# Three norms on ScalarE, two residual sums on GpSimd, clamps as reductions, a shifted half written by TensorE, and a new order of the steps

**Trace summary.** One profiled execution on the slowest core, in us unless ns is written; L12 is line 12 of the kernel. 1 busy time (PEld: TensorE's weight loads), 2 busy tenths in 40 slices (PEclk: granted clock), 3 DMA queues, 4 the chain that ended last, 5 costly groups with the idle time before them and its releaser, 6 DMA issues.

```text
span 1889.7 us, 50703 instructions
## 1 busy us (share of the span) xinstructions
PE 1642.0 (87%) x18020; PEld 1145.1 (61%) x18020; DVE 1545.3 (82%) x3727; ACT 1301.0 (69%) x4051; POOL 1240.4 (66%) x1612
## 2 busy tenths in 40 slices
PE   1577889899898989999898989989898998988875
PEld 0344656667665666766676666766666676656543
DVE  3576889888898989988897988889898998977463
ACT  1164778687777778677787868777776867767653
POOL 2273867767676777767675776777676876757451
PEclk9788999999999999999999999999999999999877
DMA  3000110111111100101110011111110010111010
GB/s 114 12 21 18 24 28 14 29 28 27 32 33 32 30 21 21 35 24 32 32 33 26 16 34 27 27 32 32 32 30 21 22 35 24 33 26 32 12 26 23
DMA packets 58131, 54.47 MB, mean 29 GB/s; under 512 B 7538, under 2 KB 42780, under 8 KB 57756
## 3 DMA queue, kind: packets, MB, share of 16 engines
q1 hardware_dynamic: 57884, 51.25, 10.4%
HBM read 13.48 MB, written 8.39 MB: 12 GB/s over the span
## 4 chain that ended last, share of the span: by engine, by line
PE 58%; DVE 13%; ACT 10%; POOL 8%; issue 8%; DMA 1%; POOLq 0%; ACTq 0%; DVEq 0%; SPq 0%
PE bank L719 8%; PE bank L746 6%; PE bank L670 5%; PE bank L758 5%; PE bank L774 5%; ACT probs L928 4%; PE bank L785 4%; PE bank L731 4%; PE bank L814 4%; PE bank L825 3%; PE bank L686 3%; POOL qk_rows L1281 3%; POOL qk_rows L1278 3%; PE bank L740 3%; DVE x_res L1007 2%
## 5 line engine op out<-in xcount | busy, mean ns | idle before, releaser
L928 ACT ACTIVATE probs<-bank,s_low 128x128 f32<-128x128 f32 x1024 | 359.3, 383 | 25.5 <-DVE s_low L1157 24.8
L1291 POOL TENSOR_TENSOR probs<-probs,s_rden 128x512 f32<-128x512 f32 x256 | 260.8, 1039 | 137.2 <-DVE s_rden L1166 136.6
L1278 POOL TENSOR_TENSOR qk_rows<-qk_rows,qk_tmp 128x512 f32<-128x512 f32 x256 | 329.6, 1287 | 12.9 <-DVE qk_tmp L1145 11.8
L1281 POOL TENSOR_TENSOR qk_rows<-qk_rows,qk_rnorm 128x512 f32<-128x512 f32 x256 | 271.0, 1059 | 20.1
L719 PE MATMUL bank<-wqkv_sb,h_cols 128*128 128x512 f16 x1152 | 275.7, 384 | 8.3 <-DVE h_cols L1119 3.7
L928 ACT ACTIVATION_READ_ACCUMULATOR probs<-bank,s_low 128x1 f32 x1024 | 229.5, 224 | 0.0
L1157 DVE TENSOR_REDUCE s_low<-bank 128x4 f32<-128x512 f32 x256 | 164.0, 681 | 70.2 <-PE bank L746 70.1
L840 ACT ACTIVATE probs_t<-bank 128x512 f32<-128x512 f32 x256 | 140.3, 596 | 99.9 <-PE bank L758 99.4
L1108 DVE TENSOR_TENSOR room<-bank,const 128x512 f32<-128x512 f32 x256 | 159.5, 683 | 43.3 <-PE bank L670 42.3
L719 PEld LDWEIGHTS bank<-wqkv_sb,h_cols 128*128 128x128 f16 x1152 | 111.2, 99 | 135.9 <-issue 14.3
L1142 DVE TENSOR_TENSOR qk_rows<-bank,rope 128x512 f32<-128x512 f32 x256 | 173.5, 678 | 11.1 <-POOL qk_rows L1281 8.8
(11 more groups left out here) (139 smaller groups left out, 3711.6 us busy)
## 6 DMA issues: line engine op xcount, KB each, us to landing
v_even<-v_rows SPq DMA_DIRECT2D x224, 128.0 KB, 2.3
x_in<-in_L_attn_x SPq DMA_DIRECT2D x16, 256.0 KB, 3.4
kept_rows<-x_in SPq DMA_DIRECT2D x16, 256.0 KB, 2.3
x_back<-kept_rows SPq DMA_DIRECT2D x16, 256.0 KB, 2.8
out<-x_back SPq DMA_DIRECT2D x16, 256.0 KB, 2.8
room<-in_constants SPq DMA_DIRECT2D x1, 1024.0 KB
hidden<-in_L_ffn_wqkv SPq DMA_DIRECT2D x1, 768.0 KB
qk_rows<-in_L_ffn_wqkv SPq DMA_DIRECT2D x1, 768.0 KB
```

What stands on the lines that cost most here:

```text
L928: act.activation(probs[st.l][:, n, :], bank[b[half]][:, c * P:(c + 1) * P], ACT.Exp, bias=s_low[st.l][:, a, n:n + 1], accum_out=s_sum[st.l ...
L1278: pool.tensor_tensor(rows(w), rows(w), qk_tmp[l][:, w, :], ALU.add).then_inc(pool_qk.of(st), 1)
L1281: pool.tensor_tensor(heads64(rows(w)), heads64(rows(w)), qk_rnorm[l][:, a, w * HEADS:(w + 1) * HEADS].unsqueeze(2).to_broadcast([P, HEADS, ...
L1291: pool.tensor_tensor(probs[l][:, mine, :], probs[l][:, mine, :], s_rden[l][:, a, mine].unsqueeze(2).to_broadcast([P, PAIRS, P]), ALU.mult) ...
```

**Old kernel.**

| | us |
|---|---|
| median of 3 runs | 1889.21 (1885.3 to 1892.0) |
| the profiled execution, its own time | 1891.67 |
| its span, first to last instruction | 1889.7 |
| PE busy | 1642.0 (87%) |
| DVE busy | 1545.3 (82%) |
| ACT busy | 1301.0 (69%) |
| POOL busy | 1240.4 (66%) |

**Computes.**

```python
x = x + layernorm(linear_attention(layernorm(x)))        # 16 heads of 8, rope, elu+1, causal, max(den, 1e-6)
x = x + layernorm(local_transformer(layernorm(x)))       # depth 2
# one layer of local_transformer:
h = shift_token(x)                 # second 64 features come from the token before
q, k, v = split(h @ wqkv)          # 8 heads of 64; q, k divided by max(norm, 1e-12), scaled, rotary with xpos
x = x + softmax(8 q k' in windows of 64, own and former) v @ wo
h = shift_token(x); h = layernorm(h) * lg + lb
a, g = split(h @ w1 + b1)
x = x + (a * gelu(g)) @ w2 + b2
```

**Modification.**

- The norms "in", "mid" and "ffn" are applied on ACT: out = Identity(scale * x + bias), with the scale 1/std and the bias -mean/std as columns. DVE makes the negated mean (a reduction over one element), POOL multiplies it by 1/std. "attn" and "out" stay on DVE.
- The two residual sums move from DVE to POOL (steps add_mid and add_out, with places of their own in POOL's queue).
- The clamps (1e-5 added to the variance, the floors of den and of the squared norms) become reductions on DVE over pairs, the second element of each pair being a constant written once.
- `h`: PE writes the second 64 features one column later itself, by matmuls with the identity; the first column is written as zeros. ACT copies and DVE lowers the whole tile in one instruction each.
- The table set of gelu is loaded by hand ahead of the first gelu's waits.
- TIMES, STARTS and HOLD are new: all queues have another order, SP's too.

```diff
 PE, step h:
+pe.matmul(to[DH:P, 0:1], ident[:, DH:P], cst("causal")[:, 0:1], start=True, stop=True)
 for j in range(NT):
-    mm = pe.transpose(to[:, j * P:(j + 1) * P], x_res[st.l][:, j, :], ident)
+    n = min(P, T - 1 - j * P)
+    pe.matmul(to[DH:P, j * P + 1:j * P + 1 + n], x_res[st.l][0:n, j, DH:D], ident[0:n, 0:n], start=True, stop=True)
+    mm = pe.transpose(to[0:DH, j * P:(j + 1) * P], x_res[st.l][:, j, 0:DH], ident)
...
 ACT:
+def normed(st, k, of, to):
+    l = st.l if ln_kinds[k] > 1 else 0
+    act.wait_ge(*pool_rstd[k].at(st))
+    for j in range(NT):
+        act.activation(to(j), of(j), ACT.Identity, bias=ln_nmr[k][l][:, j:j + 1],
+                       scale=ln_rstd[k][l][:, j:j + 1]).then_inc(act_ln[k].of(st), 1)
...
-copy(to[0:DH, 0, :], bank[b[0]][0:DH, :]).then_inc(act_h.of(st), 1)
-copy(to[DH:P, 0, 1:T], bank[b[0]][DH:P, 0:T - 1]).then_inc(act_h.of(st), 1)
+copy(h_cols[st.l][:, 0, :], bank[b[0]][:, :]).then_inc(act_h.of(st), 1)
...
-on_gelu = on_gelu or st.kind == "gelu"
+if not on_gelu and st.kind == "gelu":
+    act.preload_act_table_set("gelu_and_others")
+    on_gelu = True
...
 DVE:
-dve.tensor_scalar(ln_var[k][l][:, :], ln_mv[k][l][:, :, 1], LN_EPS, None, ALU.add)
+dve.tensor_reduce(ln_rstd[k][l][:, :], ln_mv[k][l][:, :, 1:3], AX.X, ALU.add)
+if k in ln_nmr:
+    dve.tensor_reduce(ln_nmr[k][l][:, :], ln_mv[k][l][:, :, 0:1], AX.X, ALU.add, negate=True)
...
-dve.tensor_scalar(of, of, 3.0e38, (NORM_EPS * W_SCALE) ** 2, ALU.min, ALU.max)
+dve.tensor_reduce(qk_ss[st.l][:, st.j % 2, :], of, AX.X, ALU.max)
...
 POOL:
+def add_mid(st):
+    pool.wait_ge(*dve_ln["attn"].at(st))
+    pool.tensor_tensor(x_in[:, :, :], x_in[:, :, :], y_rows[:, :, :], ALU.add).then_inc(pool_xmid.of(st), 1)
...
 SP:
 def load(st):
-    sp.wait_ge(*dve_ln["mid"].at(st, back=1))
+    sp.wait_ge(*act_ln["mid"].at(st, back=1))
 def keep(st):
-    sp.wait_ge(*dve_xmid.at(st))
+    sp.wait_ge(*pool_xmid.at(st))
 def store(st):
-    sp.wait_ge(*dve_out.at(st))
+    sp.wait_ge(*pool_out.at(st))
```

More of the change, by code:

```diff
@@ L140 @@
[L140 to L148, removed]
@@ new lines @@
+        "rope": [[19117, 21242, 22076, 22957], [41018, 42210, 43239, 44970]],
+        "max": [[21946, 22977, 23802, 25207], [43513, 45053, 45539, 46335]],
+        "rden": [[22489, 23456, 24557, 26748], [43652, 45145, 46283, 47408]],
+        "wo": [[23817, 25113, 27959, 29115], [45566, 46809, 48074, 50301]],
+        "sh": [[29349], [50974]],
+        "ln_ffn": [[29524], [51038]],
+        "h2t": [[32653], [53521]],
+        "gate": [[34626, 34695, 34749], [55480, 55481, 56852]],
+        "w2": [[36612], [59419]],
@@ L163 @@
[L163 to L170, removed]
+        "norm_in": [[4188]],
@@ L171 @@
+        "qkt": [[21154, 22654, 23098, 25012], [42856, 42910, 44992, 45445]],
+        "exps": [[22436, 23190, 24219, 25558], [44337, 45049, 45656, 47422]],
+        "pt": [[23177, 24166, 25395, 28105], [44865, 45483, 47213, 49094]],
+        "o": [[23649, 24413, 25984, 28535], [45285, 45888, 47975, 49920]],
+        "shx": [[29376], [50847]],
+        "norm_ffn": [[30894], [53126]],
+        "h2t": [[32334], [53415]],
+        "gelu": [[34406, 34436, 34838], [55346, 55634, 56172]],
     },
     "gpsimd": {
-        "r_in": [[2125]],
@@ L174 @@
[L174 to L183, removed]
@@ L184 @@
-        "r_out": [[57827]],
+        "r_in": [[3421]],
+        "ar": [[5192, 6181, 6262, 9266]],
+        "aden": [[6335, 9424, 11588, 14231]],
+        "expand": [[9255, 10328, 14011, 14667]],
+        "r_attn": [[16346]],
+        "add_mid": [[16848]],
+        "r_mid": [[17432]],
+        "norms": [[18842, 20456, 20972, 23668], [40024, 40650, 43171, 44422]],
+        "normalize": [[19481, 20918, 22392, 23744], [40380, 41072, 43704, 44936]],
+        "pn": [[22629, 23612, 24629, 25752], [43947, 45525, 46189, 47917]],
@@ L185 @@
+        "r_ffn": [[29895], [51024]],
+        "b2": [[29689], [53617]],
+        "r_out": [[60936]],
+        "add_out": [[67247]],
     },
     "sync": {
[L187 to L192, removed]
+        "load": [[3648]],
+        "keep": [[15357]],
+        "bring": [[65318]],
+        "store": [[67667]],
@@ L844, in yt, with norm_in, norm_mid, norm_ffn @@
                     copy(y_cols[:, :], bank[b[0]][:, :]).then_inc(act_yt.of(st), 1)
+                def normed(st, k, of, to):
[4 more added lines that the diff above has]
+                                       scale=ln_rstd[k][l][:, j:j + 1]).then_inc(act_ln[k].of(st), 1)
+                def norm_in(st, b):
+                    act.wait_ge(*pool_xmid.at(st, back=1))
+                    normed(st, "in", lambda j: x_in[:, j, :], lambda j: y_rows[:, j, :])
+                def norm_mid(st, b):
+                    act.wait_ge(*dve_wo.at(Step("wo", 0, NT - 1, st.n), back=NT))
+                    normed(st, "mid", lambda j: x_in[:, j, :], lambda j: x_res[0][:, j, :])
+                def norm_ffn(st, b):
+                    normed(st, "ffn", lambda j: h2_rows[:, j, :], lambda j: h2_rows[:, j, :])
                 def values_linear(st, b):
@@ L1023, in norm_attn @@
                     normed(st, "attn", lambda j: bank[b[0]][:, j * D:(j + 1) * D], lambda j: y_rows[:, j, :])
-                    dve.wait_ge(*dve_ln["attn"].at(st))
-                    dve.tensor_tensor(x_in[:, :, :], x_in[:, :, :], y_rows[:, :, :],
-                                      ALU.add).then_inc(dve_xmid.of(st), 1)
                 def ln_mid(st, b):
-                    dve.wait_ge(*dve_xmid.at(st))
+                    dve.wait_ge(*pool_xmid.at(st))
                     stats(st, "mid", lambda j: x_in[:, j, :])
-                def norm_mid(st, b):
-                    dve.wait_ge(*dve_wo.at(Step("wo", 0, NT - 1, st.n), back=NT))
-                    normed(st, "mid", lambda j: x_in[:, j, :], lambda j: x_res[0][:, j, :])
                 def ln_ffn(st, b):
```

189 lines of the change are left out of this document (100 added, 89 removed), and 32 rows, old and new, of tables (HOLD, TIMES).

**Outcome.** New time over old: 0.9716, so faster.

The changed kernel takes 1835.2 us (median of four runs, 1832.8 to 1839.2) and the kernel before, on the same chip, 1887.8. The ratio is 0.9716, with a 95% interval from 0.9692 to 0.974: faster by 53 us, where the forecast was 1869 in a range of 1850 to 1885, faster by 20. The profiled execution took 1839.2, with a span of 1836.7.

The account below looks back on a forecast made before the run. DVE was taken to bound the stretch from awo to h, PE the rest of the period. Terms sum to -1.5 us a period, -22 for 15, taking the profiled 1891.7 to 1869 us; range 1850 to 1885.

Parts of the forecast that it names:

- h on PE: PE's h step in two layers: new products and transposes take about 1.0 us, not 0.44; +1.1 a period, upper end +2.2.
- awo to h: Layer 0: more PE work queued before h cuts waits from 5.6 to 2.1, -3.5 a period; hidden waits another -1.0.
- clock: With no wait over 1.2 between awo and h, the lower PE clock goes: -2.2 us a period.
- new waits: PE waits the new order brings behind h and elsewhere: +2.6 and +1.5 us a period.
- h to aqkv: PE waits at wo, qkv's third pass (1.2), yt (0.7), aqkv and the next wo: +2.6 us a period.
- the rest: PE waits at pt of blocks 0 and 1, wo of block 1 and qkt of layer 1: +1.5 us a period.
- None of this is a term by itself: DVE's relief, 7.9 of 95.9 us a period, counts only through waits, as DVE bounds only between awo and h.
- Edits at nothing: Store on SP, gelu set, copies, remainders and POOL's bias products counted as free; store up to 1, table set 1 or so.
- DVE as the bound: Rival: DVE bounds throughout, so the new waits don't arise; -5.6 us a period, 1808 us; chance 0.23.
- Reload: Rival: reloading x_in makes PE wait 4.2 ahead of yt, lower clock returns; +2.6 a period, 1931 us; chance 0.19.
- ACT's queue: Rival: norms load ACT and wo's copies come later behind exponentials; together +1.2 us a period, 1910 us; chance 0.10.
- if the new waits don't show, and the period falls to 103: One sign that the prediction is wrong: no new PE waits, with a steady period of 103 us.

Follow-up runs that it names:

- e2: Changed kernel with the same passes of each h step grouped, shifted products first, then the transposes: 1817.7 us, ratio 0.9637.
- e1: Changed kernel with the old h step: four whole transposes, two copies on ACT, two remainders on DVE: 1818.9 us, ratio 0.9651.
- e18: Changed kernel with 20 idle transposes (2.2 us) ahead of the passes of each h: 1900.9 us, ratio 1.0079.
- e9: Changed kernel with the first residual sum written over y_rows, so the next load of x_in is issued earlier: 1835.8 us, ratio 0.9734.
- e12: Changed kernel with the early load of e9 and the in norm ahead of h's copy in ACT's queue: 1827.7 us, ratio 0.9687.
- e15: Changed kernel without gelu's table set loaded ahead of its wait: 1835.5 us, ratio 0.9727.
- e8: Kernel before, with 20 idle transposes on PE ahead of its wait for the mid norm: 1867.4 us, ratio 0.99.
- e5: Changed kernel with its in, mid and ffn norms back on DVE, at the same places: 1982.9 us, ratio 1.052.
- e16: Changed kernel with the ffn norms alone back on DVE: 1955.9 us, ratio 1.0357.
- e6: Changed kernel with the two residual sums back on DVE, at the same places: 1833.0 us, ratio 0.972.
- e14: Changed kernel with early load, old h step, and the in norm ahead of h's copies on ACT: 1857.8 us, ratio 0.9843.
- e3: All edits of the change in the order of the kernel before, moved norms and sums at their old places: 2029.7 us, ratio 1.0763.
- e17: Changed kernel with the in and mid norms alone back on DVE: 1866.5 us, ratio 0.9882.

**Why the prediction was right in direction and wrong in size.**

The account for a period, forecast and measured:

| term | forecast | measured | from |
|---|---|---|---|
| h on PE | +1.1 | +4.1 | 2 x (2.49 - 0.44) |
| awo to h | -4.5 | -4.9 | stalls of 15.6 - 0.87 - 7.6 = 7.1 before, 17.2 - 0.87 - 14.1 = 2.2 after |
| clock | -2.2 | -2.2 | windows, 0.98 to 1.00 |
| new waits (h to aqkv, the rest) | +4.1 | -0.8 | what is left of the sum |
| sum | -1.5 | -3.8 | |

The step that failed is the count of the new waits: +4.1 was forecast, and what is left of the sum for them is -0.8, 4.9 less. The h step was mis-sized the other way, by 3.0 too little, so that by luck more than half of the error cancels. The sum is off by 2.3, and 15 x 2.3 = 35 us is about the miss of 34.

- **The h step, +1.1.** The forecast took the halves of the columns to run beside each other, as in the o step. Here they don't: 2.49 is above even its upper end of 1.5. e2 shows what was left out, the turns between products and transposes (0.8).
- **From awo to h, -4.5.** Right. From awo's start the norm ends at 15.1 us (forecast 0.87 + 14.8) and PE is at h at 17.2 (0.87 + 16.6), after it; the wait for x_res is gone. That DVE had no idle time there is not quite so: ahead of rden it waits 1.1 for exponentials. Two slips nearly cancel: the 5.6 leaves out qkt's wait for its second half (0.4 a period in this stretch), and the 5.1 hidden waits take in ten that lie elsewhere.
- **From h to aqkv, +2.6.** Yt's 1.0 is what stands there. The 1.2 ahead of qkv's third pass was worked out for an h of 1.0. The load and its statistics don't wait for h's passes, so an h that is longer takes this wait away: by the forecast's own count PE comes to that pass at 21.0 with an h of 2.49, behind the remainder's 20.7. The runs agree: none with 2.49, 0.55 with 1.70 (e2), 1.7 with 0.44 (e1, with a second remainder in it). Yt's wait is another matter. It follows h's copy in ACT's queue, and is 1.0 with 1.70 (e2), with 2.49 and with 2.2 more (e18); the cause named for it, the reload, was wrong (e9, e12). The 0.95 for two wo steps and aqkv doesn't show.
- **The rest, +1.5.** Pt of blocks 0 and 1 doesn't wait, where 1.45 was counted; wo waits 0.8 (1.15), for DVE's masks and not for exponentials. By the lists of waits all that stands outside awo to h goes from 1.9 to 2.5 a period, +0.6, where the forecast has +4.1. The other 1.4 is stalls of the old order that its list doesn't show, since a wait shorter than the modelled end of the pass ahead of it leaves no idle time. The starts of PE's steps show them. Taken from one step's start to the next, less the shortest of its kind and less the clock, the stalls outside awo to h are about 7.8 a period before and 6.2 in e15, which takes as long as the changed kernel and whose trace has every mask pass. This is an estimate, and its fall of 1.6 is more than the 0.8 that the sum leaves, but it has the sign that the list lacks: behind pt the stalls fall from 1.8 to 0.4, behind w1 from 0.6 and behind yt from 0.5 to nothing, while behind qkv they grow from 0.3 to 1.9. The forecast set the new waits against the old list and not against these.
- **The clock, -2.2.** The steady windows are at 1.00, as forecast. e8 puts a price on it from the other side: 19 us, 1.3 a period, so 2.2 is its upper end.
- **"None of this is a term by itself".** DVE is under 88, as forecast, and its relief is no term while the order stays. But the order can't be had without it: e5 and e16. The rule weighed among the rivals, that of the Trainium skill's ScalarE: Activation LUTs (Rules for kernel authors), would send these norms back to VectorE; here that costs 148 us. And the rule of its GPSIMD Engine Reference (section 8, Key points) holds for the sum, 0.69 on DVE in e6 against 1.28, but without effect on the time.
- **Edits at nothing.** Gelu's set and the sums hold (e15, e6); the clamps by 6 us at most. The store on SP was not tried, nor the new order of SP or the new banks (HOLD) by themselves.
- **The rivals.** DVE as the bound: with h as measured its sum would have been -5.6 + 3.0 = -2.6, and e18, where PE's time counts in full, speaks against it as the bound; but it was right that most of the new waits don't arise, though h's length, and not DVE's relief alone, covers the one for the load. Reload and ACT's queue did not decide here, but both appear as soon as h is short (e1, e14). By the sentence of the forecast on what would make it wrong, "if the new waits don't show, and the period falls to 103", it is the case at 104.1.

**What to carry to other kernels.**

A step's length and the waits behind it are one quantity where they run beside each other: take the later of the two, and work the account again with each end of an unknown length. A list of waits holds only the waits that leave the engine idle; take the stalls of an old order from the starts of its steps. An order and its edits are one change: all edits in the old order, at the places that e3 gave them, cost 145 us, the new order without them 107, both together gain 53. Price an instruction that is moved by what runs beside it in its new place.

**What was not expected of the hardware.**

DVE's scale and shift from SBUF to SBUF has two prices. The mid norms of e17, none of them with a POOL instruction beside it, and the ffn norms of e16, all of them with one (source line, min/median/max in ns):

```profile
L1052 DVE TENSOR_SCALAR x_res<-x_in,ln_rstd_mid,ln_nmr_mid x40: 340/342/347, 381.0 to 1339.2; 128x128 f32<-128x128 f32 x40
```
```profile
L1052 DVE TENSOR_SCALAR h_rows<-h_rows,ln_rstd_ffn,ln_nmr_ffn x72: 296/1132/1310, 438.6 to 1388.6; 128x128 f32<-128x128 f32 x72
```

The same norms had a mean of 403 ns in the order of before: the price came with the new order. The norm that reads from a bank (y_rows) has 0.40 in both. It goes the other way too: in e6 the sum on DVE took 0.69 (1.51 before), while POOL's product that began 0.07 behind it took 1.53 in place of 1.04:

```profile
785.07 1.53 POOL L1312 TENSOR_TENSOR qk_rows<-qk_rows,qk_rnorm 128x512 f32<-128x512 f32 x1
```

The Trainium skill's SBUF — State Buffer, section "SBUF: two separate sides", has a port pair that VectorE (in some of its instructions) and GpSimd share: the one that starts first holds it for its whole instruction, and the other waits. These rows agree. The in norms of e17 don't quite:

```profile
388.77 2.17 DVE L1052 TENSOR_SCALAR y_rows<-x_in,ln_rstd_in,ln_nmr_in 128x128 f32<-128x128 f32 x4
```
```profile
388.31 2.04 POOL L1341 TENSOR_TENSOR probs<-probs,s_rden 128x512 f32<-128x512 f32 x2
390.31 1.01 POOL L1265 TENSOR_TENSOR ln_rstd_out<-ln_rstd_out,minus_half 128x4 f32<-128x4 f32 x1
```

The first two of the four, beside the products of 128x512, take 0.66 and 1.08. The last two run wholly beside the power of 128x4, which POOL has begun before them and which lasts 1.01, and take 0.33 each: this POOL instruction doesn't hold DVE up.
